# Attention of a small ViT tower: scores on row tiles, contexts and denominators on column tiles

### What does this kernel compute?

```python
Q = x @ Wq.T + bq                    # K and V in the same way
Q = Q.reshape(B * H, L, dh)          # B = 8 images, H = 8, L = 65, dh = 16
K = K.reshape(B * H, L, dh)
V = V.reshape(B * H, L, dh)
attn = jax.nn.softmax(jnp.einsum('bqd,bkd->bqk', Q, K) * dh ** -0.5, axis=-1)
context = jnp.einsum('bqk,bkd->bqd', attn, V)
context = context.reshape(B, L, D)
out = context @ Wo.T + bo
out = out + x                        # then a layer norm, the residual, and the experts
```

### Which lines change?

A unit is now four heads of two images (still 8 matrices of 65x65, 4 units to a half). The score matmuls use 32 rows of the array, those of their image; the block-diagonal keys and the clearing of them go. The context matmul has the values as its stationary operand (32 columns, the last 16 of them ones) and the probabilities as the moving one, so that its output has channels on partitions, 32 to an image. A second matmul with a stationary block of ones writes the sums to the other half of the partitions, repeated on 32 of them. VectorE takes the reciprocal of 64x260 sums and writes the products straight to `ctx_c` (two multiplications, since column order and head boundary do not coincide). The context transposes, their copies on ScalarE and one filling matmul go, and copies of q and k for the first units go by pairs of images.

```diff
-UG = 2
-UNIT = UG * HI
-UNITS = GROUPS // UG
+PART = GROUPS // 2
+UI = 2
+UNIT = UI * PART
+UNITS = GROUPS * HI // UNIT
...
-        k_l = sb("k_l", [EMB, HALVES, HI, TOKENS, CHUNKS])
-
-        v1 = sb("v1", [TOKENS, HALVES, GROUPS, HI, DH + 1])
+        k_l = sb("k_l", [EMB, HALVES, TOKENS, CHUNKS])
+
+        v1 = sb("v1", [TOKENS, HALVES, GROUPS, HI, 2 * DH])
+        ones = sb("ones", [TOKENS, 2 * DH])
         mx = sb("mx", [TOKENS, 2, UNIT])
         prob = sb("prob", [TOKENS, 3, UNIT, TOKENS])
         probT = sb("probT", [TOKENS, 2, UNIT, TOKENS])
-        rden = sb("rden", [TOKENS, 2, UNIT])
-        ctxn = sb("ctxn", [TOKENS, HALVES, GROUPS, HI, 32])
+        rden = sb("rden", [EMB, HT])
...
         def scores(n):
-            b = UG * (n % 2)
-            return PS[0:TOKENS, b:b + UG, 0:HT].rearrange("p g (i k) -> p g i k", k=TOKENS)
-
-
-        probTs = PS[0:TOKENS, 4:4 + UG, 0:HT].rearrange("p g (i k) -> p g i k", k=TOKENS)
-
-        pv = PS[0:TOKENS, 6, 0:UNIT * 32].rearrange("p (g d) -> p g d", d=32)
-
+            b = UI * (n % 2)
+            return PS[0:TOKENS, b:b + UI, 0:HT].rearrange("p i (g k) -> p i g k", k=TOKENS)
+
+
+        probTs = PS[0:TOKENS, 4:4 + UI, 0:HT].rearrange("p i (g k) -> p i g k", k=TOKENS)
+
+        CTX_BANK = 6
+
+        def context_rows(pair, i=0, n=UI):
+            return slice(64 * pair + 32 * i, 64 * pair + 32 * i + 32 * n)
+
+        def context(pair, i=0, n=UI):
+            return PS[context_rows(pair, i, n), CTX_BANK, 0:HT]
+
+        def denominator(pair, i=0, n=UI):
+            return PS[context_rows(1 - pair, i, n), CTX_BANK, 0:HT]
 
         def vT(h, part):
-            return PS[0:TOKENS, (4 + part, NORM_BANK)[h]].rearrange("p (g c) -> p g c", c=EMB)
-
-        def ctxT(h, part):
-            return bank((4 + part, NORM_BANK)[1 - h], PART * TOKENS)
-
+            return PS[0:TOKENS, (6 + part, NORM_BANK)[h]].rearrange("p (g c) -> p g c", c=EMB)
...
+        def unit_place(n):
+            return n // UNITS, n % UNITS // UI, UI * (n % UI)
+
+        def pair_rows(pair):
+            return slice(64 * pair, 64 * pair + 64)
+
+        def regrouped(eng, h, images=range(HI)):
+            for i in images:
                 eng.wait_ge(s_qkvc[h][i], 16)
 
-        def keys_of(eng, h, i, copy, done, tokens=slice(0, TOKENS)):
-            rows = slice(32 * i, 32 * i + 32)
-            eng.wait_ge(s_qkvc[h][i], 16)
-            copy(k_l[rows, h, i, tokens].rearrange("p t j -> p j t"), qkv_c[rows, h, :, 1, tokens]).then_inc(done, 1)
+        def chunk_rows(t, h, c, rows=slice(0, EMB), tokens=slice(0, TOKENS)):
+            return (t[rows, h, tokens].rearrange("p t j -> p j t"), qkv_c[rows, h, :, c, tokens])
...
-                sp.wait_ge(s_ctxc, 2 * (h + 1))
                 for i in range(HI):
+                    sp.wait_ge(s_ctxn, h * UNITS + UNITS - 1 + i // UI)
                     sp.dma_start(ctx_f[:, h, i, :], ctx_c[32 * i:32 * i + DH, h]).then_inc(s_ctxf[h], 16)
...
-            nc.gpsimd.memset(k_l[:, 0], 0.0).then_inc(s_zk, 1)
-            nc.gpsimd.memset(v1[:, :, :, :, DH:DH + 1], 1.0).then_inc(s_ones, 1)
-            nc.gpsimd.memset(ctxn[:, :, :, :, DH:32], 0.0).then_inc(s_zctx, 1)
+            nc.gpsimd.memset(v1[:, :, :, :, DH:2 * DH], 1.0).then_inc(s_ones, 1)
+            nc.gpsimd.memset(ones[:], 1.0).then_inc(s_ones, 1)
...
-            def values_in(h):
-                regrouped(pool, h)
-                nc.gpsimd.tensor_copy(v_l[:, h].rearrange("p t j -> p j t"), qkv_c[:, h, :, 2]).then_inc(s_lv, 1)
-
-            values_in(0)
-            pool.wait_ge(s_zk, 2)
-            pool.wait_ge(s_lv, 1)
-            for i in range(HI - 1):
-                if i >= 1:
-                    pool.wait_ge(s_lk1, i)
-                keys_of(pool, 1, i, nc.gpsimd.tensor_copy, s_lk1)
-            pool.wait_ge(s_lk1, HI - 1)
-            values_in(1)
-            pool.wait_ge(s_lv, 2)
-            keys_of(pool, 1, HI - 1, nc.gpsimd.tensor_copy, s_lk1)
+            regrouped(pool, 0)
+            nc.gpsimd.tensor_copy(*chunk_rows(v_l, 0, 2)).then_inc(s_lv, 1)
+            regrouped(pool, 1)
+            nc.gpsimd.tensor_copy(*chunk_rows(k_l, 1, 1)).then_inc(s_lk1, 1)
+            nc.gpsimd.tensor_copy(*chunk_rows(v_l, 1, 2)).then_inc(s_lv, 1)
...
-            def context_out(h, part):
-                act.wait_ge(s_ctxT, 2 * h + part + 1)
-                src = ctxT(h, part)
-                t_mid, j_mid = PART * TOKENS // CHUNKS, PART * TOKENS % CHUNKS
-                if part == 0:
-                    nc.scalar.copy(ctx_c[:, h, 0:j_mid, t_mid], src[:, t_mid * CHUNKS:PART * TOKENS])
-                    whole, tokens = src[:, 0:t_mid * CHUNKS], slice(0, t_mid)
-                else:
-                    nc.scalar.copy(ctx_c[:, h, j_mid:CHUNKS, t_mid], src[:, 0:CHUNKS - j_mid])
-                    whole, tokens = src[:, CHUNKS - j_mid:PART * TOKENS], slice(t_mid + 1, TOKENS)
-                nc.scalar.copy(ctx_c[:, h, :, tokens].rearrange("p j t -> p t j"),
-                               whole.rearrange("p (t j) -> p t j", j=CHUNKS)).then_inc(s_ctxc, 1)
 
...
-            act.wait_ge(s_zk, 1)
-            keys_of(act, 0, 0, nc.scalar.copy, s_lk)
+            def keys(pair):
+                regrouped(act, 0, range(UI * pair, UI * pair + UI))
+                nc.scalar.copy(*chunk_rows(k_l, 0, 1, pair_rows(pair), slice(0, SPLIT))).then_inc(s_lk, 1)
+
+            keys(0)
             qk_out(1)
-            keys_of(act, 0, 3, nc.scalar.copy, s_lk, slice(0, SPLIT))
-            keys_of(act, 0, 3, nc.scalar.copy, s_lk, slice(SPLIT, TOKENS))
+            keys(1)
+            nc.scalar.copy(*chunk_rows(k_l, 0, 1, tokens=slice(SPLIT, TOKENS))).then_inc(s_lk, 1)
...
-            dve.wait_ge(s_zk, 1)
-            keys_of(dve, 0, 1, nc.vector.tensor_copy, s_lkd)
-            keys_of(dve, 0, 2, nc.vector.tensor_copy, s_lkd)
-            queries(0, slice(0, SPLIT))
+            queries(0)
+            queries(1)
             value_out(1)
-            queries(0, slice(SPLIT, TOKENS))
+            nc.vector.tensor_copy(*chunk_rows(q_l, 0, 0, tokens=slice(SPLIT, TOKENS))).then_inc(s_lq, 1)
...
             def context_norm(n):
-                h, u = n // UNITS, n % UNITS
+                h, part, i0 = unit_place(n)
+                pair = i0 // UI
+                rows = context_rows(pair)
+                t_mid, j_mid = PART * TOKENS // CHUNKS, PART * TOKENS % CHUNKS
                 dve.wait_ge(s_pv, n + 1)
-                nc.vector.reciprocal(rden[:, n % 2], pv[:, :, DH]).then_inc(s_rden, 1)
+                nc.vector.reciprocal(rden[rows], denominator(pair)).then_inc(s_rden, 1)
                 dve.wait_ge(s_rden, n + 1)
-                nc.vector.tensor_tensor(
-                    ctxn[:, h, UG * u:UG * u + UG, :, 0:DH],
-                    pv[:, :, 0:DH].rearrange("p (g i) d -> p g i d", g=UG),
-                    rden[:, n % 2].rearrange("p (g i) -> p g i", g=UG).unsqueeze(3)
-                    .to_broadcast([TOKENS, UG, HI, DH]), ALU.mult).then_inc(s_ctxn, 1)
+                if part == 0:
+                    edge, edge_j, whole, tokens = slice(t_mid * CHUNKS, HT), slice(0, j_mid), slice(0, t_mid * CHUNKS), slice(0, t_mid)
+                else:
+                    edge, edge_j, whole, tokens = (slice(0, CHUNKS - j_mid), slice(j_mid, CHUNKS), slice(CHUNKS - j_mid, HT),
+                                                   slice(t_mid + 1, TOKENS))
+                nc.vector.tensor_tensor(ctx_c[rows, h, edge_j, t_mid], context(pair)[:, edge], rden[rows, edge],
+                                        ALU.mult)
+                nc.vector.tensor_tensor(ctx_c[rows, h, :, tokens].rearrange("p j t -> p t j"),
+                                        context(pair)[:, whole].rearrange("p (t j) -> p t j", j=CHUNKS),
+                                        rden[rows, whole].rearrange("p (t j) -> p t j", j=CHUNKS),
+                                        ALU.mult).then_inc(s_ctxn, 1)
 
...
             def unit_scores(n):
-                h, g0 = unit_place(n)
+                h, part, i0 = unit_place(n)
                 if n >= 2:
                     pe.wait_ge(s_sub, n - 1)
-                if n == 0:
-                    pe.wait_ge(s_lq, 1)
-                    pe.wait_ge(s_lk, 2)
-                    pe.wait_ge(s_lkd, 2)
-                if n == 2:
-                    pe.wait_ge(s_lq, 2)
-                    pe.wait_ge(s_lk, 3)
+                if n < UI:
+                    pe.wait_ge(s_lq, n + 1)
+                    pe.wait_ge(s_lk, n + 1)
+                if n == UI:
+                    pe.wait_ge(s_lq, UI + 1)
+                    pe.wait_ge(s_lk, UI + 1)
                 if n == UNITS:
                     pe.wait_ge(s_lq1, 1)
-                    pe.wait_ge(s_lk1, HI)
+                    pe.wait_ge(s_lk1, 1)
                 q_h = q_l[:, h].rearrange("p t j -> p (t j)")
-                k_h = k_l[:, h].rearrange("p i t j -> p i (t j)")
```

(153 more changed lines are left out.)

2 lines of the change are left out of this document (removed).

### What did one profiled run look like?

The page is one execution under the profiler, slowest core; times in us unless marked ns, Lnnn a source line. Parts: engine busy times, 40 slices in busy tenths (PEclk is TensorE's granted clock), DMA queues, the critical chain, the costliest instruction groups (busy, mean ns, idle before and its releaser), DMA issues.

```text
span 89.0 us, 1461 instructions
## 1 busy us (share of the span) xinstructions
PE 78.4 (88%) x516; PEld 60.9 (68%) x516; DVE 52.1 (59%) x144; ACT 44.2 (50%) x89; POOL 17.5 (20%) x22
## 2 busy tenths in 40 slices
PE   4999698979979799979899979699999999699970
PEld 3778367548748489856886958377676888378850
DVE  4947662338786728537814248972365888694710
ACT  0854769768647673574346464739644272400000
POOL 7811492002349910000000000000523000000000
PEclk9999999999999999999999999999999999999999
DMA  1999900160270000001100002000000000010001
GB/s 21 327 388 419 401 7 0 44 135 1 61 118 7 0 0 4 7 4 30 30 0 0 7 0 45 15 0 0 0 0 0 7 0 0 0 60 0 0 0 60
DMA packets 4330, 4.89 MB, mean 55 GB/s; under 512 B 1634, under 2 KB 3426, under 8 KB 4196
## 3 DMA queue, kind: packets, MB, share of 16 engines
q1 hardware_dynamic: 3892, 4.19, 15.4%
q10 hardware_dynamic: 432, 0.62, 2.3%
HBM read 3.48 MB, written 0.27 MB: 42 GB/s over the span
## 4 chain that ended last, share of the span: by engine, by line
PE 53%; DVE 17%; ACT 10%; DMA 8%; SPq 4%; issue 4%; ACTq 0%; DVEq 0%
PE PS L1153 14%; DMA qkv_c<-qkv_f 8%; PE PS L909 5%; PE PS L1026 5%; SPq L348 4%; PE PS L1107 4%; PE PS L1005 3%; ACT lnv L461 3%; ACT rstd L464 2%; DVE mx L691 2%; DVE prob L696 2%; PE PS L954 2%; PE PS L1141 2%; PE PS L927 2%; PE PS L963 2%
## 5 line engine op out<-in xcount | busy, mean ns | idle before, releaser
L1153 PE MATMUL PS<-hsc,weo_s 128*128 128x260 f32 x56 | 14.0, 382 | 0.0
L832 DVE TENSOR_TENSOR hsc<-hid,PS 128x520 f32<-128x520 f32 x14 | 9.4, 692 | 4.5 <-PE PS L1141 4.5
L1153 PEld LDWEIGHTS PS<-hsc,weo_s 128*128 128x128 f32 x56 | 9.9, 190 | 2.0
L909 PE MATMUL PS<-zeros 128*128 128x256 f32 (+1 forms) x30 | 9.8, 457 | 1.2 <-DVE zeros L601 1.2
L1026 PEld LDWEIGHTS PS<-v,probT 65*65 65x65 f32 x128 | 8.5, 139 | 3.0 <-ACT probT L522 2.6
L1026 PE MATMUL PS<-v,probT 65*65 65x17 f32 x128 | 8.7, 210 | 1.0 <-ACT probT L522 1.0
L691 DVE TENSOR_REDUCE mx<-PS 65x8 f32<-65x520 f32 x8 | 5.6, 696 | 6.4 <-PE PS L1005 6.4
L402 POOL TENSOR_TENSOR hsp<-hid,cb_s 128x520 f32<-128x520 f32 x2 | 2.6, 1284 | 33.5 <-ACT cb_s L565 33.5
L1005 PE MATMUL PS<-k_l,q_l 128*65 128x260 f32 x32 | 8.4, 383 | 0.0
L909 PEld LDWEIGHTS PS<-zeros 128*128 128x128 f32 x30 | 6.8, 237 | 2.3 <-DVE zeros L601 1.2
L1107 PE MATMUL PS<-flat,win_s 128*128 128x260 f32 x32 | 7.9, 385 | 0.0
(11 more groups left out here) (147 smaller groups left out, 136.8 us busy)
## 6 DMA issues: line engine op xcount, KB each, us to landing
weo_s<-weo SPq DMA_DIRECT2D x1, 1024.0 KB, 7.3
qkv_c<-qkv_f SPq DMA_DIRECT2D x8, 97.5 KB, 3.5
wtok_s<-wtok SPq DMA_DIRECT2D x2, 256.0 KB, 3.7
win_s<-win SPq DMA_DIRECT2D x1, 512.0 KB, 5.4
ctx_f<-ctx_c SPq DMA_DIRECT2D x8, 32.5 KB, 2.1
out<-o_s SPq DMA_DIRECT2D x2, 130.0 KB, 1.8
x_s<-patches ACTq DMA_DIRECT2D x1, 256.0 KB, 3.1
x_s<-patches SPq DMA_DIRECT2D x1, 256.0 KB, 4.7
```

The source lines that it names most:

```text
L832: nc.vector.tensor_tensor(hsc[:, n % 3], hid[:, h, NK:PAIRS], bank(cb_bank(e), HT).unsqueeze(1).to_broadcast([EMB, NK, HT]), ALU.mult).the ...
L909: mm(bank(b, n), zeros[:, 0:EMB], zeros[:, 0:n], start=True, stop=True)
L1153: last = mm(bank(y_bank(h), HT), weo_s[:, e, k], src[:, k], start=False, stop=(e == EXPERTS - 1 and k == NK - 1))
```

### How fast was the old version?

| | |
|---|---|
| median of 3 runs | 90.82 us (90.78 to 92.11) |
| profiled execution, its own time | 90.78 us |
| profiled execution, span | 89.0 us |
| TensorE matmul busy | 78.4 us (88%) |
| VectorE busy | 52.1 us (59%) |
| ScalarE busy | 44.2 us (50%) |
| GpSimd busy | 17.5 us (20%) |
| chain that ended last | PE 53%, DVE 17%, ACT 10%, DMA 8% |

### What did the forecast say?

VectorE, at 4.1 us a unit, was to set the attention stage's pace: 90.8 + 7.2 (to `z`) + 1.7 (to `zf`) = 99.7 us. Predicted 99.5 us, 8 times in 10 between 94.5 and 103.5; slower by over 2%: 0.85.

### What happened to the run time?

New time over old: 1.0988, so slower.

The changed kernel takes 100.78 us (99.84 to 101.53) beside 91.34 us for the kernel before in the same comparison: 1.0988 times, 95% interval 1.0909 to 1.1067. The profiled execution took 99.84 us with a span of 97.8 us, 8.8 us more than before.

The account below looks back on a forecast made before the run.

Parts of the forecast that it names:

- the sum (99.7 us): Whole kernel: 90.8 us before, plus 7.2 to `z` and 1.7 between `z` and `zf`, gives 99.7 us.
- The reciprocal costs 4.5 to 8 ns an element: VectorE, attention: reciprocal length goes from 8 to 260 elements, so 1.3 to 2.2 us, taken as 2.1.
- The division costs 2.7 us: VectorE, attention: reciprocal plus short (0.16) and long (0.42) product, 2.7 us instead of 0.5; VectorE needs 4.1 us a unit.
- The first scores start 1.2 us sooner: Attention start: shorter copies let first scores start about 1.2 us sooner; VectorE starts at 22.5 instead of 23.7 us.
- `z` at 55.0 us: Attention end: eight shifts (11.2), seven divisions (18.9) and about 2.4 us of waits put `z` at 55.0, was 47.8.
- The last division delays `zf` by 1.7 us: Between `z` and `zf`, 3.7 us apart: the eighth division starts about 2.7 us after `z`, delaying `zf` some 1.7 us.
- a streaming reciprocal would give about 88.5 us: VectorE, attention: at 1.04 ns an element a division takes about 1.0 us, VectorE stays under TensorE; faster by over 2%: 0.09.

Follow-up runs that it names:

- the second set: Changed kernel, long reciprocal kept, with up to four zero matmuls a unit before transposes and contexts and four more before the router: 100.38 us, 1.0972.

### Why was the prediction right?

The main cause is the reciprocal. It went from 8 elements on a partition to 260 and from 0.199 us to 1.78 us in each of eight units, on the engine that already did the maximum and the subtraction. With a plain copy of the same 260 elements in its place, and nothing else changed, the ratio to the kernel before fell from 1.099 to 1.042: 5.7 of the 9.9 points. TensorE's granted clock fell to the lower level in both. With the copy and the clock held at full speed by filler matmuls (of zeros, only there to keep TensorE busy) set into TensorE's gaps the ratio was 1.010; with the long reciprocal and the clock nearly held it was 1.101. Those last two differ in the place and number of fillers too, so the other 3 points belong to the copy and the held clock together and not to the reciprocal alone.

The forecast time of 99.5 us and the kind of cost were right; that the sum (99.7 us) came out so near the profiled execution (99.84 us; the median was 100.78) is partly luck, since its errors cancel twice, at `z` (the first half's residual rows) and behind `zf` (its rows for the router).

Point by point:

- *The reciprocal costs 4.5 to 8 ns an element, so 1.3 to 2.2 us, taken as 2.1.* Right in kind, the size a little high. From 8 to 260 elements the time rose by 1.58 us, 6.3 ns an element, six times the 1.04 ns of the other operations. Two tiny reciprocals had been enough to see it. The Trainium skill, page "VectorE: DVE Perf Modes", section "First, the fixed hardware budget", says that the reciprocal is an iterated division with a repeat count of 8. Read as eight steps of 1.04 ns an element that would be an estimate of 2.2 us for 260 elements; the trace has 1.78, so it agrees in kind and is too high by about a fifth.
- *The division costs 2.7 us, and VectorE, at 4.1 us a unit, sets the pace.* Right: 2.5 us from the start of a reciprocal to the end of its products, 4.03 us from reciprocal to reciprocal on average (28.66 us to 56.85 us in seven turns). The long product was undersized, 0.59 us against 0.42.
- *The first scores start 1.2 us sooner, so VectorE starts at 22.5 us.* Wrong in size: the first maximum started at 23.41 us against 23.72, though the first scores started 0.6 us sooner and ended 1.0 us sooner. It stands in VectorE's queue behind two query copies, the values' bias and a third copy of 0.81 us, and these took up most of what the earlier scores had gained.
- *`z` at 55.0 us.* It came at 54.97, but by errors that cancel: VectorE started 0.9 us later and waited 0.65 us longer for TensorE (3.05 us against 2.4), and its work was 1.6 us shorter, the shorter reciprocals less the longer products.
- *The last division delays `zf` by 1.7 us.* It delayed it by 0.7 (4.41 us between `z` and `zf`, was 3.69). The last contexts came sooner than assumed: that reciprocal started 1.9 us behind `z`, not 2.7.
- *Nothing was said of TensorE's clock.* This was the real gap. The clock fell to the 1.2 GHz level at 28.0 us, before the first long reciprocal, after a microsecond (25 to 26) in which TensorE was busy for 0.12 us; in the kernel before it was busy for 0.50 in the same microsecond and the clock held. It came back at 52 us and fell again at 62.2. The queue of matmuls at the lower clock in front of the router's transposes cost 1.1 us, which stood in for the error on `zf`. In the stage itself VectorE waited for TensorE only 2.0 us after the fall (0.46 and 1.53), so the clock can hardly have cost more than that there.
- *On the other side, a streaming reciprocal would give about 88.5 us.* The test of that case, the copy of the same size, gave 96.3 us when the clock fell and 92.3 us with it held. So even with a cheap operation the change did not pay in any form that was tried. The forecast for the other side left out the clock; how much of its 2.3 us of gain the removed transposes and the sooner start would have given without fillers at full clock was not measured.

Holding the clock with fillers gained much with the short operation and nothing with the long one: with the copy the ratio went from 1.042 to 1.010, with the long reciprocal from 1.099 to 1.101 or 1.097, by two sets of fillers. That nothing is a sum: in the second set the queue before the router's transposes gave back its 1.1 us and `z` came 1.2 us later behind the fillers. So with the long reciprocal the clock cost 1.1 us and at most 2.0 more, and its share of the 9.4 us depends on what else holds the stage. What remains open is the last 1.0%: in the copy's fastest kernel fillers are 30% of the chain of waits from 31 to 47 us, so they could account for it, but their share was not separated from the two products (0.75 us where one of 0.29 stood) or ScalarE's order. Nor were the placed fillers tried with the long reciprocal.

### What carries over to other kernels?

Ask of every operation how its length depends on the elements in a partition's row, and price it from two sizes in the trace before its shape is changed. Broadcasting sums through TensorE looks cheap, but here it turned 8 reciprocals on a partition into 260. When a change makes TensorE's work shorter or another engine's longer, look at what TensorE does in the meantime: if it falls to the lower clock, a later repair of the first cost can bring back only a part. Fillers are a load of their own: before reading a held clock that gained nothing as a clock worth nothing, look at what the fillers took from the stage.

### What did the runs show of the hardware?

- The reciprocal of 64x260 took 1.78 us from PSUM and 1.72 us from SBUF; 65x8 took 0.199 and 65x4 0.17. A copy of 64x260 took 0.43.
- Column tiles ran side by side. In the changed kernel at full clock the 32 records of a unit's contexts and sums, of 65 columns each, began within 0.44 us and were over after 0.66 (27.22 to 27.88), where the 16 records of a unit's old contexts, of 17 columns, took 1.08 (at 27.27 us):

```profile
27.22 0.25 PE L1010 MATMUL PS<-probT,v 65*32 65x65 f32 x2
27.23 0.25 PE L1013 MATMUL PS<-probT,ones 65*32 65x65 f32 x2
...
27.64 0.23 PE L1010 MATMUL PS<-probT,v 65*32 65x65 f32 x2
27.66 0.22 PE L1013 MATMUL PS<-probT,ones 65*32 65x65 f32 x2
```

  The Trainium skill, page "TensorE: Matmul & The Clock Gate", part "Packing small matmuls — row/col tiling", says that matmuls in different column tiles run concurrently; the trace agrees. So the new layout did shorten TensorE's work: from 24 to 28 us, before the first fall of the clock, TensorE was busy 2.85 us, and 3.50 in the kernel before.
- The clock fell in the kernel before too once a 1.72 us operation was added on VectorE: 0.50 from 32 to 62 us. With the copy in place of the reciprocal, one filler a unit behind the wait for the probabilities did not hold it (it fell while TensorE stood idle in that wait), and at the lower clock these fillers took the kernel from 96.3 to 103.7 us. Fillers in the gaps held it (92.3 us). So did up to four a unit behind the waits, at full clock throughout, but then they were 48% of the chain of waits from 30 to 50 us and the kernel took 98.9 us.
